# MoE spreading stage: VectorE's weight split in ScalarE's step, a ring of four for the last split, spare rows filled beside the first LoRA stage

**Trace summary.** One profiled execution on the slowest core, in us unless ns is written; L12 is line 12 of the kernel. 1 busy time (PEld: TensorE's weight loads), 2 busy tenths in 40 slices (PEclk: granted clock), 3 DMA queues, 4 the chain that ended last, 5 costly groups with the idle time before them and its releaser, 6 DMA issues. The chain is left out here.

```text
span 2147.3 us, 41333 instructions
## 1 busy us (share of the span) xinstructions
PE 1588.2 (74%) x10560; PEld 1288.7 (60%) x10561; DVE 1325.4 (62%) x3690; ACT 801.1 (37%) x1929; POOL 662.5 (31%) x762
## 2 busy tenths in 40 slices
PE   4978999998754555459999938783565549999950
PEld 3866333336754545459999933453454539999950
DVE  6754767776654454556666668764444546666658
ACT  2134555552113323235555512113233215555520
POOL 0001444442004454414444410002544504444430
PEclk9989999999885667779999968895667669999985
DMA  3046333320013232434444453102332434444447
GB/s 110 1 137 237 87 88 89 89 60 0 1 56 101 96 122 98 142 104 123 120 120 120 120 211 118 39 0 86 111 103 96 162 87 123 120 121 120 120 165 290
DMA packets 179561, 230.35 MB, mean 107 GB/s; under 512 B 68457, under 2 KB 136905, under 8 KB 178889
## 3 DMA queue, kind: packets, MB, share of 16 engines
q1 hardware_dynamic: 147780, 150.68, 24.2%
q0 software_dynamic: 26112, 73.44, 9.5%
q10 hardware_dynamic: 5584, 5.25, 0.7%
HBM read 134.87 MB, written 101.06 MB: 110 GB/s over the span
## 5 line engine op out<-in xcount | busy, mean ns | idle before, releaser
L997 POOL DMA_INDIRECT expert_rows<-moe_spread_router_rows,moe_spread_router_slot_i x256 | 248.3, 970 | 588.5 <-DVE moe_spread_router_slot_i L990 514.7
L1452 POOL DMA_INDIRECT y_rows<-moe_routed_y,moe_routed_dest x288 | 277.0, 962 | 436.6 <-DVE moe_routed_y L1393 426.8
L1428 PE MATMUL moe_routed_ps_h<-moe_w_hi,moe_routed_xT_hi 128*128 x576 | 212.3, 369 | 1.1 <-DVE moe_routed_xT_lo L1372 1.1
L604 ACT ACTIVATE at_w<-at_s 128x1024 f32<-128x1024 f32 x192 | 155.7, 812 | 125.0 <-PE at_s L664 121.1
L1428 PE MATMUL moe_routed_ps_h<-moe_w_lo,moe_routed_xT_hi 128*128 x576 | 187.6, 326 | 0.0
L1428 PE MATMUL moe_routed_ps_h<-moe_w_hi,moe_routed_xT_lo 128*128 x576 | 187.4, 325 | 0.0
L1372 DVE TENSOR_TENSOR moe_routed_xT_lo<-moe_routed_ps_x,moe_routed_xT_hi 128x256 fp32r<-128x256 f32 x288 | 122.4, 425 | 99.7 <-ACT moe_routed_xT_hi L1343 99.5
L683 PE MATMUL at_o<-at_w,at_v 128*32 128x512 f32 (+3 forms) x1536 | 164.8, 502 | 1.7 <-POOL at_w L571 1.7
L1384 DVE TENSOR_TENSOR moe_routed_hid_in<-moe_routed_first,moe_routed_ps_h 128x176 f32<-128x176 f32 x288 | 97.3, 338 | 109.2 <-ACT moe_routed_first L1357 108.5
L1439 PE MATMUL moe_routed_ps_y<-moe_w_hi,moe_routed_hT_hi 88*128 x576 | 162.6, 282 | 0.3
L1412 PE MATMUL moe_routed_ps_x<-ident,moe_routed_rows 128*128 128x128 f32 x576 | 113.6, 279 | 66.3 <-DMA moe_routed_rows<-expert_rows 59.0
(11 more groups left out here) (248 smaller groups left out, 4089.9 us busy)
## 6 DMA issues: line engine op xcount, KB each, us to landing
moe_routed_rows<-expert_rows SPq DMA_DIRECT2D x288, 128.0 KB, 2.1
parts<-pr_parts SPq DMA_DIRECT2D x16, 1024.0 KB, 5.4
sm_sm_combine_rows<-y_rows SPq DMA_DIRECT2D x32, 512.0 KB, 4.5
combine_rows<-y_rows SPq DMA_DIRECT2D x32, 512.0 KB, 5.9
Q_staged<-parts SPq DMA_DIRECT2D x192, 64.0 KB, 2.2
K_staged<-parts SPq DMA_DIRECT2D x192, 64.0 KB, 2.2
moe_raw<-in_w SPq DMA_DIRECT2D x64, 176.0 KB
moe_spread_raw<-in_w SPq DMA_DIRECT2D x128, 88.0 KB
```

Source lines behind the costliest of these rows:

```text
L604: nc.scalar.activation(w[n % W_BUFS][:, :, c:], ps_s[n % S_SLOTS][:, :, c:], ACT.Relu).then_inc(w_ready[0], 1)
L997: self.nc.gpsimd.indirect_dma_start(out=self.xg[:, :], out_offset=bass.IndirectOffsetOnAxis(ap=self.slot_i[g % 2][:, k, j:j + 1], axis=0), ...
L1428: last = nc.tensor.matmul(ps_h[q][:, 0:2 * HID], xT[a][q][:, k, :], w13[b][:, k, bass.ds(expert, 1), :].rearrange("p a n -> p (a n)"), sta ...
L1452: nc.gpsimd.indirect_dma_start(out=out[:, :], out_offset=bass.IndirectOffsetOnAxis(ap=dest[:, p:p + 1].bitcast(I32), axis=0), in_=y[p % RI ...
```

**Timings so far.**

| what | value |
|---|---|
| time, median of 3 runs | 2147.58 us (2141.25 to 2148.32) |
| the profiled execution | 2149.02 us, span 2147.3 us |
| PE busy | 1588.2 us (74%) |
| DVE busy | 1325.4 us (62%) |
| ACT busy | 801.1 us (37%) |
| POOL busy | 662.5 us (31%) |
| DMA | 230.35 MB, mean 107 GB/s |

**Reference program.**

```python
def _L1_ffn_ref(x, gate_w, gate_b, w1_shared, w2_shared, w3_shared, w1_routed, w2_routed, w3_routed):
    TOP_K = 4
    n_experts = w1_routed.shape[0]          # 16
    logits = jnp.einsum('ed,btd->bte', gate_w, x)
    scores = jax.nn.sigmoid(logits) + gate_b
    weights, indices = jax.lax.top_k(scores, TOP_K)
    weights = weights / weights.sum(-1, keepdims=True)
    shared_out = jax.nn.silu(x @ w1_shared) * (x @ w3_shared) @ w2_shared
    ...
    return shared_out + routed_out
x = x + 0.5 * _L0_ffn_ref(_layernorm(x, axis=-1), ...)
x = x + _L0_attn_ref(_layernorm(x, axis=-1), ...)
x = x + 0.5 * _L0_ffn_ref(_layernorm(x, axis=-1), ...)
x = x + 0.5 * _L1_ffn_ref(_layernorm(x, axis=-1), ...)
x = x + _L1_attn_ref(_layernorm(x, axis=-1), ...)
x = x + 0.5 * _L1_ffn_ref(_layernorm(x, axis=-1), ...)
```

**Modification.** In `spread`, VectorE's `split(2g)` and `split(2g + 1)` stand in the group in which ScalarE makes the high parts, from group 0 on, and the two splits after the last group go. The last split uses four buffers, two of them in the router's first row buffer; each expert's two halves come by one transfer and are subtracted by one instruction. The spare rows are filled by SyncE in a block of the first LoRA stage, and the block of its own goes.

```diff
-def lora_ffn(nc, name, sem, X, norm, w_lora, w_dense, w_b, ident, iota8):
+def lora_ffn(nc, name, sem, X, norm, w_lora, w_dense, w_b, ident, iota8, spare=None):
...
         with nc.Block() as block:
+            if spare:
+                @block.sync
+                def _(sp):
+                    spare_filled = sem(name + "_spare_filled")
+                    sp.dma_start(spare[0], spare[1]).then_inc(spare_filled, 16)
+                    sp.wait_ge(spare_filled, 16)
...
-        raw = [raw13[p] + [sb(f"{name}_raw{p}{j}", [HK, DIM])[:, :] for j in range(2)] for p in range(2)]
+        raw2 = [sb(f"{name}_raw{p}", [HK, 2, DIM]) for p in range(2)]
+        raw = [raw13[p] + [raw2[p][:, j, :] for j in range(2)] for p in range(2)]
+        again = [raw2[p][:, :, :] for p in range(2)] + [router.rows[0][0:HK, 2 * p:2 * p + 2, 0:DIM] for p in range(2)]
...
                     router.choose(dve, g)
-                    if g:
-                        split(2 * g - 2)
+                    split(2 * g)
                     for n in second_half:
                         slot(n)
                     router.place(dve, g)
-                    if g:
-                        split(2 * g - 1)
+                    split(2 * g + 1)
...
-                for e in range(2 * GROUPS - 2, 2 * GROUPS):
-                    split(e)
                 for n in range(4 * (GROUPS - 1), 4 * GROUPS):
                     slot(n)
...
                 dve.wait_ge(y_added, TILES)
                 for e in range(EXPERTS):
-                    dve.wait_ge(again_loaded[e % 2], 16 * 2 * (e // 2 + 1))
-                    for j in range(2):
-                        last = vec.tensor_tensor(w2[1][0:HK, j, e, :], raw[e % 2][2 + j],
-                                                 w2[0][0:HK, j, e, :].bitcast(F32), ALU.subtract)
-                    last.then_inc(again_used, 1)
+                    dve.wait_ge(again_loaded[e % 4], 16 * (e // 4 + 1))
+                    vec.tensor_tensor(w2[1][0:HK, :, e, :], again[e % 4], w2[0][0:HK, :, e, :].bitcast(F32), ALU.subtract
+                                      ).then_inc(again_used, 1)
...
                 for e in range(EXPERTS):
                     if e < 2:
                         sp.wait_ge(high_ready, 4 * (EXPERTS - 1 + e))
+                    elif e < 4:
+                        sp.wait_ge(router.spread[0], 16 * SLICE * (GROUPS // 2))
                     else:
-                        sp.wait_ge(again_used, e - 1)
-                    for j in range(2):
-                        sp.dma_start(raw[e % 2][2 + j], raw_of(2 + j, e)).then_inc(again_loaded[e % 2], 16)
+                        sp.wait_ge(again_used, e - 3)
+                    sp.dma_start(again[e % 4], again_of(e)).then_inc(again_loaded[e % 4], 16)
...
-            sp.dma_start(xg[REGION:X_ROWS, :], pad_rows[EXPERTS * P:(EXPERTS + SPARE) * P, :]).then_inc(filled, 16)
-            sp.wait_ge(filled, 16)
...
-                lora_ffn(nc, "ffn1", sem, X, norm, w_lora, w_dense, w_b[:, :], ident[:, :], iota8)
+                lora_ffn(nc, "ffn1", sem, X, norm, w_lora, w_dense, w_b[:, :], ident[:, :], iota8,
+                         spare=(xg[REGION:X_ROWS, :], inp["pad_rows"][EXPERTS * P:(EXPERTS + SPARE) * P, :]))
...
-            fill_spare(nc, sem, xg, inp["pad_rows"])
```

More of the change, by code:

```diff
@@ L999, in scatter, with spread @@
                     in_=self.rows[g % 2][:, j, :], in_offset=None).then_inc(self.spread[g % 2], 16)
-def spread(nc, sem, name, X, norm, ident, router_tables, slot_no, ebase, ws, raw_of, w13, w2, tile_table, pad_rows,
+def spread(nc, sem, name, X, norm, ident, router_tables, slot_no, ebase, ws, raw_of, again_of, w13, w2, tile_table, pad_rows,
            shares, xg):
@@ L1030, in spread @@
         raw_loaded = [sem(f"{name}_raw_loaded{p}") for p in range(2)]
-        again_loaded, again_used = [sem(f"{name}_again_loaded{p}") for p in range(2)], sem(name + "_again_used")
+        again_loaded, again_used = [sem(f"{name}_again_loaded{p}") for p in range(4)], sem(name + "_again_used")
         table_links, tile_ready, table_turned = (sem(f"{name}_{n}") for n in ("table_links", "tile_ready", "table_turned"))
@@ L1602, in raw_of, with again_of @@
                 return inp["w2"][(j - 2) * HK:(j - 1) * HK, e * DIM:(e + 1) * DIM]
+            def again_of(e):
+                return inp["w2"][:, e * DIM:(e + 1) * DIM].rearrange("(k p) n -> p k n", p=HK)
             spread(nc, sem, name + "_spread", X, norm, ident,
@@ L1606, in moe @@
                    ebase[:, :], (ws13, ws2, rows, xT[0], xT[1], first, hid, hT[0], hT[1],
-                    group_xT, raw13), raw_of, w13, w2,
+                    group_xT, raw13), raw_of, again_of, w13, w2,
                    (tile_row[:, :], tile_expert[:, :], pad_start[:, :]), inp["pad_rows"], shares, xg)
@@ L1875, in macaron_kernel @@
             norm = Norm(nc, keep)
+            xg = nc.dram_tensor("expert_rows", [X_ROWS, ROW], F32).ap()
             with ExitStack() as mem:
@@ L1899, in macaron_kernel @@
             shares = keep("shares", [P, TILES, TOP_K])
-            xg = nc.dram_tensor("expert_rows", [X_ROWS, ROW], F32).ap()
             y_dram = nc.dram_tensor("y_rows", [Y_ROWS, DIM], F32).ap()
             next_stage()
-            fill_spare(nc, sem, xg, inp["pad_rows"])
             moe(nc, sem, "moe1", X, norm, ident[:, :], inp, (xg, y_dram), shares)
```

**Predicted.** It took TensorE's idle time, passed from step to step, as what counts in the spreading stage. Savings of 46 (groups) + 25 (last split) + 9 (spare rows) = 80 us gave 2067 us, range 2040 to 2090.

**Effect.** The edit saved 4.5% of the run time.

| | before | after |
|---|---|---|
| time, median of 4 runs | 2144.43 us (2141.25 to 2148.32) | 2047.12 us (2043.31 to 2052.68) |
| the profiled execution | 2149.02 us, span 2147.3 us | 2052.68 us, span 2051.0 us |
| ratio, 95% interval | | 0.9547 (0.9517 to 0.9578) |

97 us, or 4.5%, faster. The forecast was 2067 us; the time lies inside its range of 2040 to 2090 us.

What follows compares the result with a forecast made beforehand.

Steps and rivals of the forecast that it cites:

- the groups: Spreading stage of both MoE blocks: TensorE's gaps of 3.3 us per group, over seven groups and two blocks, save 46 us.
- the last split: Last split in both blocks: four buffers hide 26.5 us of reload waits, about 25 us go, counting in full.
- the spare rows: Filling ahead of the first MoE block: moved beside the first LoRA stage it waits for nothing, about 9 us go.
- up to 4 us for each of the 28 waits: Groups: if idle time behind ScalarE's raw-weight waits is passed on more fully than TensorE's gaps show, nearer 2030 us.
- TensorE's other work and the routing chain stay: Groups: only TensorE's gaps behind the late load go, 46 us in two blocks; its remaining work and routing are unchanged.
- four buffers instead of two should hide that: Last split: reload waits of 26.5 us vanish; an estimated 16 double-width subtractions of about 0.8 us set the pace.
- The way to a slower time: VectorE stands at 32 splits for ScalarE's casts, 51 us more, 34 us saved elsewhere, about 2165 us; chance of slower 0.02.

**Why the prediction was right, and where its sizes were off.**

The main cause: ScalarE waited 242.9 us for raw expert weights, because VectorE released their two buffers a group late, and what of this wait reached TensorE cost about 60 to 67 of the 97 us that the kernel got faster. With only VectorE's subtraction moved into ScalarE's group the kernel took 2080.2 us against 2141.9, and with only a third buffer, the subtraction left late, 2081.6 us. Two different ways to load earlier give the same time, so it is the load, not the order of the subtractions. With everything changed except the subtraction's place, the kernel took 2112.5 us against 2047.1.

The total came closer than its terms: the groups were forecast 21 us too small, the last split 5 us and the spare rows 1 us too large, so the misses cancelled in part.

**The groups: right in mechanism, 46 us forecast, 67.5 us in the traces.** The forecast read TensorE's gaps in one group, 3.3 us, and multiplied by seven groups and two blocks. That part held: over all groups the gaps of this kind add up to 48 us, and all are gone. The other size that it gave, up to 4 us for each of the 28 waits, was too much: the gaps come to 1.7 us a wait and all of the groups' gain to 2.4 us. (With 4 us a wait its own sum would be about 2002 us, not the 2030 that it names.) The step that failed is "TensorE's other work and the routing chain stay". Two things were not counted:

- TensorE's own busy time for the same 800 matmuls per block fell, from 140.1 and 141.7 us to 135.0 and 132.2 us, 14.5 us in all. In the lines of the kernel before, a group whose second tile came after a 1.42 us gap ran that tile's products at the slow rate, 0.49 us each:

```profile
746.46 0.66 PE L1184 MATMUL moe_spread_ps_x<-ident,moe_rows 128*128 128x128 f32 x2 [1.42 <-DVE moe_xT_lo L1096]
...
747.94 0.49 PE L1200 MATMUL moe_spread_ps_h<-moe_ws_lo,moe_xT_hi 128*128 128x352 f32 x1
748.23 0.49 PE L1200 MATMUL moe_spread_ps_h<-moe_ws_hi,moe_xT_hi 128*128 128x352 f32 x1
```

  In the changed kernel the second tile follows at once, and from its third product on the products take 0.32 us:

```profile
728.60 0.63 PE L1187 MATMUL moe_spread_ps_x<-ident,moe_rows 128*128 128x128 f32 x2
...
730.04 0.32 PE L1203 MATMUL moe_spread_ps_h<-moe_ws_lo,moe_xT_hi 128*128 128x352 f32 x1
```

  The granted clock was 0.50 of full speed (1.2 GHz) from 746.4 to 750.4 us before, and 0.91, a mean of 1.2 and 2.4 GHz, from 729.7 to 731.6 us after. Not every group of before was slow here: another one, behind a gap of 1.66 us, ran its second tile at 1.00.

- The gap behind the last group, where VectorE makes the table of tiles, fell too. It was 9.33 us in the first block before:

```profile
885.31 0.66 PE L1184 MATMUL moe_spread_ps_x<-ident,moe_rows 128*128 128x128 f32 x2 [9.33 <-DVE moe_xT_lo L1096]
```

  and 5.45 us after:

```profile
846.49 0.66 PE L1187 MATMUL moe_spread_ps_x<-ident,moe_rows 128*128 128x128 f32 x2 [5.45 <-DVE moe_xT_lo L1105]
```

  With only the third buffer it was 7.42 us, since the two leftover splits (four subtractions, 1.9 us) still stood there. The other 1.9 us are the late load, for which VectorE stood before as well, through ScalarE's cast:

```profile
883.38 0.96 DVE L1118 TENSOR_TENSOR moe_w_lo<-moe_raw,moe_w_hi 128x352 fp32r<-128x352 f32 x2 [1.88 <-ACT moe_w_hi L1068]
```

  So half of the 3.9 us is the late load and half those two splits. In both blocks that is 7.6 us, of which 3.6 us go back to the first group (the gap behind it rose from 3.25 to 5.00 us in one block, from 3.28 to 5.14 in the other), where VectorE now makes two splits more ahead of the next group.

48 + 14.5 + 7.6 - 3.6 = 66.5 us; 1 us of the 67.5 is left open.

**The last split: 25 us forecast, 19.6 us measured.** The step that failed is "four buffers instead of two should hide that": VectorE still waits 9.9 us in both blocks, where the forecast left none. These are the first reloads of two buffers in the first block, VectorE's and SyncE's rows:

```profile
866.07 1.29 DVE L1173 TENSOR_TENSOR moe_w_lo<-moe_spread_raw,moe_w_hi 88x512 fp32r<-88x512 f32 x2
866.78 0.89 SPq L1264 DMA_DIRECT2D moe_spread_raw<-in_w  x2
867.28 1.28 DVE L1173 TENSOR_TENSOR moe_w_lo<-moe_spread_router_rows,moe_w_hi 88x512 fp32r<-88x512 f32 x2
867.99 0.89 SPq L1264 DMA_DIRECT2D moe_spread_router_rows<-in_w  x2
869.39 0.69 DVE L1173 TENSOR_TENSOR moe_w_lo<-moe_spread_raw,moe_w_hi 88x512 fp32r<-88x512 f32 x1 [0.83 <-DMA moe_spread_raw<-in_w]
...
871.92 1.44 DVE L1173 TENSOR_TENSOR moe_w_lo<-moe_spread_router_rows,moe_w_hi 88x512 fp32r<-88x512 f32 x2 [0.89 <-DMA moe_spread_router_rows<-in_w]
```

The first buffer, released and loaded again at 866.8 us, was used at 869.4, a trip of 2.6 us. In this time VectorE has only the other three buffers to work on, until 868.6: that is 1.8 us, and the 0.8 us left are the wait. The third buffer's trip, from 868.0 to 871.9 us, was 3.9 us already. All trips that a wait marks lie between 2.6 and 4.1 us with four buffers, and between 2.4 and 3.0 us in the kernel that has two and is else the same, so in the deeper ring a trip took longer; the runs do not show why. The two buffers still cost that kernel 18.5 us more in the two last splits. The double-width subtraction took 0.69 us where the forecast had 0.8, and VectorE's busy time in the two splits fell by 2.9 us: 26.5 - 9.9 + 2.9 = 19.5 of the 19.6 us.

The Trainium skill's "DMA: Bandwidth & Descriptors", section "Anatomy of one DMA — SWDGE (gpsimd) path", puts a fixed cost of about 2 us on a transfer that GpSimd issues, most of it until the last byte is confirmed. The transfers here are issued by SyncE; the trips with two buffers, 2.4 to 3.0 us for 176 KB, are near that, and those with four are up to 4.1 us.

**The spare rows: 9 us forecast, 8.2 us in the trace.** VectorE's idle time ahead of the first MoE block fell from 10.99 to 1.27 us, by 9.7 us, but the block starts only 8.2 us earlier, since the stages ahead of it took 1.5 us longer. Whether the filling costs them something is not shown: the three kernels that are alike up to there start that block at 637.0, 643.3 and 638.8 us, which differs by more.

**The way to a slower time did not come about.** The forecast's other outcome, about 2165 us, had VectorE stand at each split for ScalarE's casts. It never did in either block: its subtractions had 0.0 us idle ahead of them, since ScalarE casts while VectorE still works on the routing chain.

**What to carry to other kernels.**

When an engine waits for a load, look at who releases the buffer and when in its own list it does so: moving the last reader earlier and adding a buffer were worth the same here (62 and 60 us), and the former takes no memory. Price such a wait by the gaps of the engine that sets the pace, not by the wait's own sum (242.9 us of waiting held 60 to 67 us), but sum all gaps, those behind the last step too, and look at whether its instructions run slower behind a gap. A ring hides its reloads when the work on its other buffers lasts longer than a reload's trip: here three subtractions, 1.8 us, against trips of 2.6 to 4.1 us left 9.9 us of waits. Take the trip from the deeper ring, since it was longer there than with two buffers (2.4 to 3.0 us).

**What was not expected of the hardware.**

TensorE's busy time for the same 1600 matmuls fell by 14.5 us when short gaps of 0.8 to 4 us ahead of it were closed. The kernels with the gaps show 140.1 to 141.7 us per block, the four without them 131.5 to 135.0 us. In the rows, a group with a gap of 1.42 us stayed at a granted clock of 0.50 through its second tile, while without it the clock had risen within that tile. Another group ran its second tile at 1.00 behind a gap of 1.66 us, so what a single gap costs is not shown; only the sums over the blocks are.
